# Edge gathers of a graph layer: a wait for the preceding chunk's first 15 row sets ahead of each chunk

**Profiler page.** The page is one execution under the profiler, slowest core; times in us unless marked ns, Lnnn a source line. Parts: engine busy times, 40 slices in busy tenths (PEclk is TensorE's granted clock), DMA queues, the critical chain, the costliest instruction groups (busy, mean ns, idle before and its releaser), DMA issues.

```text
span 2692.1 us, 30086 instructions
## 1 busy us (share of the span) xinstructions
PE 1117.9 (42%) x6713; PEld 1041.0 (39%) x6714; DVE 1279.8 (48%) x3334; ACT 353.7 (13%) x1023; POOL 1780.4 (66%) x1910
## 2 busy tenths in 40 slices
PE   7222322332222232232232232232235669999980
PEld 6222322232222232232222232232235658888870
DVE  6434434434434434434434433433436876666657
ACT  3000000000000000000000000000002534344435
POOL 3777777777777777777777777777773763333326
PEclk9666566666666666666666666656665569999995
DMA  6222222222222222222222222222221585655658
GB/s 192 57 57 54 56 54 56 55 56 55 56 54 56 55 56 55 56 54 56 54 56 55 56 56 54 56 54 56 54 57 42 170 264 198 204 199 188 195 169 270
DMA packets 162092, 249.05 MB, mean 93 GB/s; under 512 B 48422, under 2 KB 103783, under 8 KB 161796
## 3 DMA queue, kind: packets, MB, share of 16 engines
q0 software_dynamic: 59712, 134.70, 20.2%
q1 hardware_dynamic: 102340, 113.91, 13.5%
HBM read 210.65 MB, written 38.69 MB: 93 GB/s over the span
## 4 chain that ended last, share of the span: by engine, by line
POOL 44%; issue 24%; DVE 14%; DMA 7%; DVEq 5%; PE 5%; ACT 1%; SPq 0%; POOLq 0%; ACTq 0%
POOL rows L233 44%; DMA rows<-node_table,index 4%; DVEq L1481 3%; DVE p_part L818 2%; DVE p_y L1704 1%; PE p_y L1649 1%; PE p_h L1639 1%; DVE second L1684 1%; DVE hid_t L1676 1%; DVE shared L810 1%; DVE back L1689 1%; DMA out<-shared 1%; DVEq L733 1%; DMA node_table<-rows 1%; DMA token_rows<-in_x 1%
## 5 line engine op out<-in xcount | busy, mean ns | idle before, releaser
L233 POOL DMA_INDIRECT rows<-node_table,index x1563 | 1476.2, 944 | 542.2 <-issue 500.1
L742 PE MATMUL p_win<-hot_ex,msg 128*65 128x128 f32 x3136 | 567.7, 365 | 1406.2 <-DVE hot_ex L850 1406.2
L742 PEld LDWEIGHTS p_win<-hot_ex,msg 128*65 128x65 f32 x3136 | 545.9, 199 | 1427.9 <-issue 1427.9
L815 DVE TENSOR_TENSOR rows<-rows,p_attr 128x1088 f32<-128x1088 f32 x98 | 126.2, 1288 | 1089.5 <-DMA rows<-node_table,index 1089.5
L1490 POOL DMA_INDIRECT expert_rows<-ys,back x104 | 102.0, 981 | 264.4 <-DVE ys L1709 189.6
L775 ACT ACTIVATE p_ex<-score,neg_shift 128x64 f32<-128x64 f32 x98 | 31.1, 318 | 1620.2 <-DVE score L835 1620.2
L850 DVE TENSOR_TENSOR hot_ex<-hot,p_ex 128x2048 f32<-128x2048 f32 x98 | 223.0, 2276 | 0.0
L1639 PE MATMUL p_h<-xt,shared 128*128 128x128 f32 x1664 | 210.6, 280 | 6.4 <-ACT xt L1581 6.1
L1639 PEld LDWEIGHTS p_h<-xt,shared 128*128 128x128 f32 x1664 | 198.2, 193 | 30.9 <-ACT xt L1581 28.4
L1649 PE MATMUL p_y<-shared,hid_t 128*128 x832 | 198.7, 382 | 5.3 <-DVE hid_t L1676 4.8
L1649 PEld LDWEIGHTS p_y<-shared,hid_t 128*128 128x128 f32 x832 | 151.2, 192 | 22.4 <-issue 5.9
(11 more groups left out here) (251 smaller groups left out, 1152.5 us busy)
## 6 DMA issues: line engine op xcount, KB each, us to landing
shared<-in_w SPq DMA_DIRECT2D x120, 512.0 KB, 4.0
rows<-node_table,index POOLq DMA_INDIRECT x1563, 2.5
xs<-dispatched SPq DMA_DIRECT2D x104, 129.5 KB, 3.4
shared<-expert_rows SPq DMA_DIRECT2D x12, 896.0 KB, 8.4
token_rows<-in_x SPq DMA_DIRECT2D x7, 768.0 KB, 9.1
out<-shared SPq DMA_DIRECT2D x6, 896.0 KB, 8.2
node_table<-rows SPq DMA_DIRECT2D x7, 408.0 KB, 2.9
dispatched<-pad_row SPq DMA_DIRECT2D x17, 129.5 KB
```

The lines of the kernel that those rows point to most:

```text
L233: pool.indirect_dma_start(out=rows[:, s, k, :], out_offset=None, in_=table, in_offset=bass.IndirectOffsetOnAxis(ap=index[:, s, k:k + 1], a ...
L742: last = pe.matmul(psum[0:MSG, u * HEADS * W:(u + 1) * HEADS * W], msg[:, k, :], weighted[:, k, :, :].rearrange("p h w -> p (h w)"), start ...
L815: dve.tensor_tensor(rows[:, s, :, 0:COLS], rows[:, s, :, 0:COLS], attr_p[:, 0, :].unsqueeze(2).broadcast_to([P, K, COLS]), ALU.mult)\
```

**Old kernel.**

| what | value |
|---|---|
| median of three runs | 2694.57 us |
| the profiled execution's own time | 2693.86 us |
| its span in the trace | 2692.1 us |
| GpSimd busy | 1780.4 us (66%) |
| of it the gathers (line 233), 1563 of them | 1476.2 us, 944 ns each |
| idle just before the gathers | 542.2 us, 500.1 us of it issue |
| VectorE busy | 1279.8 us (48%) |
| VectorE idle before a chunk's first operation (line 815), 98 times | 1089.5 us, ended by the gathers |
| TensorE busy | 1117.9 us (42%) |

**Task.**

```python
h_fwd = h @ W_forward.T                     # h: layernorm(x), 6250 x 256 -> 64
h_rev = h @ W_reverse.T
messages = h_fwd[src] * direction[:, 0:1] + h_rev[src] * direction[:, 1:2]
scores = jnp.einsum('ef,hf->eh', messages, attn_forward[0])   # 4 heads
scores = jax.nn.leaky_relu(scores, negative_slope=0.2)
exp_scores = jnp.exp(scores - scores.max(axis=0, keepdims=True))
sum_exp = jax.ops.segment_sum(exp_scores, dst, num_segments=N)
norm = exp_scores / (sum_exp[dst] + 1e-10)
outs = [jax.ops.segment_sum(messages * norm[:, hd:hd + 1], dst, num_segments=N) for hd in range(H)]
...
```

**Modification.** GpSimd gets a third wait ahead of each chunk's gathers: the first 15 sets of the preceding chunk must have landed. So that this can be counted, the last set of each chunk signals a semaphore of its own, and VectorE waits for both semaphores. SyncE's index load now waits for the messages of the chunk that used the slot, no longer for that chunk's gathers.

```diff
-        def gather(pool, s, ks, done):
+        def gather(pool, s, ks, closing):
             for k in ks:
                 pool.indirect_dma_start(out=rows[:, s, k, :], ...)\
-                    .then_inc(done, 16)
+                    .then_inc(last_row[s] if k == closing else gathered[s], 16)
...
             def arrived(c, it):
-                return 16 * (K * it + (K_LAST if final(c) else K))
+                return 16 * ((K - 1) * it + (K_LAST if final(c) else K) - 1)
...
             def _(sp):
                 def step(c, s, it, _):
-                    after(sp, gathered[s], 16 * K * it)
+                    after(sp, msg_ready, c - RING + 1)
                     sp.dma_start(index[:, s, :], src[c] ...).then_inc(index_ready[s], 16)
...
             def _(pool):
                 def step(c, s, it, _):
                     pool.wait_ge(index_ready[s], 16 * (it + 1))
                     after(pool, msg_ready, c - RING + 1)
+                    after(pool, gathered[1 - s], 16 * (K - 1) * (it + s))
                     settle(pool, turns)
                     begun = EARLY_SETS if isinstance(c, int) and c == EARLY else 0
-                    gather(pool, s, range(begun, K_LAST if final(c) else K), gathered[s])
+                    sets = K_LAST if final(c) else K
+                    gather(pool, s, range(begun, sets), sets - 1)
...
                 def step(c, s, it, loaded):            # VectorE
                     dve.wait_ge(gathered[s], arrived(c, it))
+                    dve.wait_ge(last_row[s], 16 * (it + 1))
```

More of the change, by code:

```diff
@@ L227, in stage_edges @@
         gathered = [esem(f"gathered{s}") for s in range(RING)]
+        last_row = [esem(f"last_row_set_gathered{s}") for s in range(RING)]
         prepared = esem("edges_prepared")
-        def gather(pool, s, ks, done):
+        def gather(pool, s, ks, closing):
             for k in ks:
@@ L363, in _ @@
                     pool.wait_ge(index_ready[s], 16)
-                    gather(pool, s, range(K if s < EARLY else EARLY_SETS), gathered[s])
+                    gather(pool, s, range(K if s < EARLY else EARLY_SETS), K - 1)
             @block.scalar
```

**Forecast.** The prediction took GpSimd's gathers, one every 1.25 us, as the edge stage's bound. About 96 borders at 0.76 us each add 73 us to 2694.6, giving 2767 us, range 2728 to 2788.

**Outcome.** Change in run time: +2.9%.

The changed kernel takes 2771.5 us (median of 8 runs, 2770.1 to 2777.7), the kernel before 2694.8 us beside it: ratio 1.029, 95% interval 1.0279 to 1.0301. It is slower by 76.7 us; the traced spans differ by 80.9 us (2692.1 to 2773.0).

A forecast was written before the change was run, and what follows sets the result against it.

The forecast's parts named there:

- The bound: Edge stage: GpSimd starts a gather every 1.25 us, across chunk borders too, with no slack to take in a delay.
- When the fifteenth lands: Chunk border: fifteenth gather lands near 1030.3, when the next chunk's first gather started before; the wait alone costs almost nothing.
- The restart: Chunk border: after the landing it waited for, GpSimd needs 0.75 us to start its next gather.
- the forecast 0.76 us a border: Each chunk border gets longer by about 2.51 + 0.75 - 2.50 = 0.76 us; about 96 borders wait.
- The rival: Chunk border: fifteenth lands before the sixteenth's issue ends, restart hides in the 0.30 us; 2695 us, same 0.08.
- The rest of the change costs nothing: Edge stage: VectorE's split wait is covered by 11 us idle a chunk; the index load, 7 us later, still fits.

**Why the prediction was right.**

The main cause of the slowdown: GpSimd sets the pace of the edge stage, and at 96 chunk borders it is now blocked until the preceding chunk's fifteenth gather has landed and then needs about 0.78 us to start again. Landing and restart together are longer than the two gather periods that the border took before, by 0.84 us a border, 80.4 us in all, in a traced span that grew by 80.9 us. Waiting for 14 sets instead, with the same instructions, brought the border back to 0.30 us of idle and the time to 2693.5 us, beside 2701.9 of the kernel before on that chip; waiting for all 16 took 2901.5 us there in one run, 2.09 us more a border than before.

- The bound: right. Gathers followed each other at 1.25 us with no slack, and GpSimd's added idle time, 80.9 us, came out in the span. A gather's own 944 ns didn't change.
- When the fifteenth lands: right. It was put about where the next chunk's first gather used to start (2.51 us after its own start, against two periods, 2.50 us); after the change the chain shows 2.52 us at one border and 2.55 as the mean of 60.
- The restart: right. It was put at 0.75 us, from the expert stage, where GpSimd starts the same kind of instruction 0.85 us after a VectorE instruction ends; the 0.1 us less was a guess. Measured: 0.78 us from the landing, of it 0.73 to 0.75 from GpSimd's semaphore instruction at every border. Landing and restart were each put about 0.04 us too short, so the forecast 0.76 us a border was 0.84, and 73 us were 80.
- The rival, that the landing comes early enough for the restart to hide: this is what happens with 14 sets. One gather less asked for gives 1.25 us, more than was missing at the border (0.84 us).
- The rest of the change costs nothing: true of the cost, but it was read as neutral, and that was the step that missed. With the index load changed alone the kernel took 2702.3 us beside 2702.5; with the semaphores split alone (the last set of each chunk on one of its own) it took 2675.1 us, 1% less, and 13 stalls of about 1.85 us ahead of a chunk's second gather were gone (24.1 us). The new wait brings such stalls back, 16 of them and 24.9 us. Without the wait the change took 0.9908 of the time before. So the wait costs about 103 us; the trace shows 80 at the borders and 25 in stalls, and the split's gain is used up by the second. That the sum came out close is in this part luck: the two are nearly equal, and the forecast knew of neither.

Of the profile's reading, the Trainium skill's "Perfetto Trace Analysis", section "DMA Instruction — SWDGE (GPSIMD)", says that such an instruction's record ends when the descriptors are made, not when the data have moved. The trace agrees: the record lasts 0.94 us, the landing comes 2.52 us after its start.

**What to carry to other kernels.**

A wait put on the engine that sets the pace costs the restart after it even when what it waits for arrives just when the engine would have gone on: compare the landing with the next start, and leave at least the restart (here 0.78 us, by a landing) between them. Asking for one gather fewer, 1.25 us earlier, made the same wait free at the border, though 18.1 us of the stalls came with it. And look at the longest wait of a group, not at its mean alone: the 2.2 us in the line of GpSimd's issue waits stood for 13 stalls, 1% of this kernel's time, and one semaphore more took them away as long as GpSimd did not wait on its own gathers.

**What the hardware showed that was not expected.**

GpSimd stalls now and then while it issues gathers, with nothing in the profile that ends the wait. The first stall stands ahead of the 114th gather in each of the five kernels that stall, and then one comes every 112 gathers (before, and with the index load changed alone, about 1.85 us above the usual each) or every 96 (with GpSimd's wait on its gathers: 1.56 us with the first 15 or all 16 sets asked for, 1.13 us with 14). When the last set of a chunk signals a semaphore of its own and GpSimd waits on no gather, none of 1563 gathers shows a stall, and a wait of the same form on another engine's count brings none. That count is reached about 9.6 us ahead of the chunk, though, so it isn't shown whether the stalls come from the semaphore waited on or from GpSimd being held until just before its next gather.

GpSimd's waits run well ahead of its gathers when nothing holds them: the semaphore instruction that follows a chunk's waits passes 11.8 us (median) before the chunk's first gather in the kernel before, 1.15 us with 14 sets asked for, 0.74 us with 15 and with 16. The last is the restart, and it varies by no more than 0.02 us.

Two pages of the Trainium skill bear on the 114. "SBUF — State Buffer", section "SBUF size: 192, 224, or 256?", gives the rings of the software descriptor generator 16 KiB of each partition; "DMA: Bandwidth & Descriptors", sections "The descriptor swizzle" and "Terms", gives 9 read and 9 write descriptors of 16 bytes an engine for a transfer of 1 MiB to 128 partitions. An estimate from these, if a ring has the 16 KiB of one partition and a gather of 128 rows makes as many descriptors as that transfer: 1024 descriptors a ring, 113 gathers until it is full. The first stall is where that puts it, so making room in a full ring is a possible reason. It isn't shown: no trace has a record of that work, and three of the kernels issue the same 1563 gathers without a stall. What the division of the semaphores and GpSimd's own wait change in it, and why a stall's length differs by kernel, stays open.
